# Local attention of a two-layer network: aggregate one tile later, weights transposed instead of multiplied by a diagonal, 1/Z applied after the sum

### What does this kernel compute?

```python
x_n = x_flat / jnp.maximum(n, NORM_EPS)                 # unit vectors, 96 channels
sims = jnp.einsum('bpc,bpwc->bpw', x_n, x_n[:, idx_w, :])
sims = jnp.where(valid[None], sims, NEG)
top_sim, top_idx = jax.lax.top_k(sims, 8)
wts = jax.nn.softmax(top_sim, axis=-1)
feats = x_flat[jnp.arange(B)[:, None, None], idx_g]     # idx_g: the pixels of top_idx
agg = jnp.einsum('bpk,bpkc->bpc', wts, feats)
enhanced = agg + x_ln
```

### What does the change do?

Four things are edited, all in the attention loop of TensorE and VectorE.

- The loop runs two rounds past the last tile, and the aggregate and what follows it belong to tile t-2. TensorE's round t becomes: similarities of t, aggregate of t-2, keys of t, weights of t-1, turn of the aggregate of t-2. VectorE's: search and replacement of t, scaling of t-2, copy of t-1, 1/Z of t, add of t-2.
- The weights are turned by transposes with the identity (line 828) instead of f32 matmuls with `diag`; `diag` is gone.
- The aggregate is summed the other way round: the turned weights are the stationary operand, so queries come out on the partitions (line 809). VectorE multiplies by 1/Z while it takes this out of PSUM into the tile `agg` (line 1090), and one more transpose turns it (line 835) into bank 7, columns 128 to 255, from where the add reads it. 1/Z has three buffers instead of two.
- The two similarity matmuls of a tile come first, then its two masks (lines 793 and 797), where before each half had its mask right behind it.

```diff
-                for t in range(TILES + 1):
+                def sims(t):
...
+                    for hf in range(2):
+                        mm(PS[:, 2 * (t % 2) + hf, 0:KEYS // 2], tb("query", t, C),
+                           xn_img[:, ky + 10 * hf:ky + 10 * hf + 10, kx:kx + KEY_X], start=True, stop=False,
+                           skip_group_check=True)
+                    for hf in range(2):
+                        last = mm(PS[:, 2 * (t % 2) + hf, 0:KEYS // 2], MQ[:, :],
+                                  MK[:, mask + hf * KEYS // 2:mask + (hf + 1) * KEYS // 2], start=False, stop=True,
+                                  skip_group_check=True)
+                    last.then_inc(s_ready.sem, 1)
+
+                def aggregate(t):
+
+                    pe.wait_ge(wt_sb.sem, wt_sb.at(b, t + 1))
+                    pe.wait_ge(kt_sb.sem, kt_sb.at(b, t + 1))
+                    if t >= 1:
+                        pe.wait_ge(enh_ready.sem, enh_ready.at(b, t))
+                    for k in range(NKC):
+                        last = mm(PS[:, 7, 0:C], tb("wtsT", t, KC)[:, k * 128:(k + 1) * 128],
+                                  tb("keysT", t, KC)[:, k * C:(k + 1) * C], start=(k == 0), stop=(k == NKC - 1))
+                    last.then_inc(agg_psum.sem, 1)
...
+                def turn_weights(t):
+
+                    pe.wait_ge(wts_ready.sem, wts_ready.at(b, t + 1))
+                    if t >= 1:
+                        pe.wait_ge(wt_sb.sem, wt_sb.at(b, t))
+                    for k in range(NKC):
+                        last = nc.tensor.transpose(PS[0:KC, 4 + k // 4, (k % 4) * 128:(k % 4) * 128 + 128],
+                                                   tb("wts", t)[:, k * KC:(k + 1) * KC], ident)
+                    last.then_inc(wt_psum.sem, 1)
+
+                def turn_aggregate(t):
+
+                    pe.wait_ge(agg_sb.sem, agg_sb.at(b, t + 1))
+                    nc.tensor.transpose(PS[0:C, 7, 128:256], tb("agg", t)[:, 0:C], ident)\
+                        .then_inc(turned_psum.sem, 1)
+
+                for t in range(TILES + 2):
                     if t < TILES:
...
+                        sims(t)
+                    if t >= 2:
+                        aggregate(t - 2)
                     if t < TILES:
...
+                        turn_keys(t)
+                    if 1 <= t <= TILES:
+                        turn_weights(t - 1)
+                    if t >= 2:
+                        turn_aggregate(t - 2)
...
+                    if r >= 0:
+                        dve.wait_ge(agg_psum.sem, agg_psum.at(b, r + 1))
+                        dve.wait_ge(rz_ready.sem, rz_ready.at(b, r + 1))
                         if r >= 2:
-                            dve.wait_ge(agg_psum.sem, agg_psum.at(b, r - 1))
-                        v.tensor_copy(tb("wtsT", r, KC), PS[0:KC, 4:6, :].rearrange("p a n -> p (a n)")
+                            dve.wait_ge(turned_psum.sem, turned_psum.at(b, r - 1))
+                        v.tensor_scalar(tb("agg", r)[:, 0:C], PS[:, 7, 0:C], small(T_RZ + r % 3, 128), None, ALU.mult)\
+                            .then_inc(agg_sb.sem, 1)
...
```

More of the change, by code:

```diff
@@ L213, in build @@
         for name, width in [("query", 128), ("keys", KEYS), ("rest", KEYS), ("exp", KEYS), ("wts", KEYS),
-                            ("keysT", NKC * C), ("wtsT", NKC * 128), ("diag", 128)]:
+                            ("keysT", NKC * C), ("wtsT", NKC * 128), ("agg", 128)]:
             tile_at[name] = (at, width)
@@ L782, in _ @@
                 pe.wait_ge(lvar_ln.sem, lvar_ln.at(b))
-                for t in range(TILES + 1):
-                    if t < TILES:
[L785 to L810, removed]
-                    if t < TILES:
[L812 to L828, removed]
@@ new lines, in sims @@
+                def sims(t):
+                    i, j = divmod(t, NT_X)
+                    ky, kx = key_origin(i, j)
+                    mask = (kind(i, NT_Y) * 3 + kind(j, NT_X)) * KEYS
+                    pe.wait_ge(k_ready.sem, k_ready.at(b, t + 1))
+                    if t >= 2:
+                        pe.wait_ge(exp_ready.sem, exp_ready.at(b, t - 1))
+                        pe.wait_ge(rest_ready.sem, rest_ready.at(b, t - 1))
+                    for hf in range(2):
[7 more added lines that the diff above has]
+                    last.then_inc(s_ready.sem, 1)
@@ new lines, in turn_keys @@
+                def turn_keys(t):
+                    if t >= 1:
+                        pe.wait_ge(kt_sb.sem, kt_sb.at(b, t))
+                    for k in range(NKC):
+                        last = nc.tensor.transpose(PS[0:KC, 6, k * C:(k + 1) * C],
+                                                   tb("keys", t, C)[:, k * KC:(k + 1) * KC], w("ident", C, 0, C))
+                    last.then_inc(kt_psum.sem, 1)
+                def turn_weights(t):
+                    pe.wait_ge(wts_ready.sem, wts_ready.at(b, t + 1))
+                    if t >= 1:
+                        pe.wait_ge(wt_sb.sem, wt_sb.at(b, t))
+                    for k in range(NKC):
+                        last = nc.tensor.transpose(PS[0:KC, 4 + k // 4, (k % 4) * 128:(k % 4) * 128 + 128],
+                                                   tb("wts", t)[:, k * KC:(k + 1) * KC], ident)
+                    last.then_inc(wt_psum.sem, 1)
@@ L1052, in _ @@
                 xl_img = image(u(XL, L, C))
-                for t in range(TILES + 1):
+                for t in range(TILES + 2):
+                    r = t - 2
                     if t < TILES:
```

34 lines of the change are left out of this document (17 added, 17 removed).

### Where does the old version spend its time?

One profiled execution on the slowest core, in us unless ns is written; L12 is line 12 of the kernel. 1 busy time (PEld: TensorE's weight loads), 2 busy tenths in 40 slices (PEclk: granted clock), 3 DMA queues, 4 the chain that ended last, 5 costly groups with the idle time before them and its releaser, 6 DMA issues.

```text
span 5749.8 us, 53173 instructions
## 1 busy us (share of the span) xinstructions
PE 3981.1 (69%) x12984; PEld 1903.9 (33%) x12984; DVE 4640.6 (81%) x3901; ACT 3475.2 (60%) x3784; POOL 3865.7 (67%) x2948
## 2 busy tenths in 40 slices
PE   6766666668676666666867666666677766666667
PEld 4422222234442222222444222222244322222223
DVE  4499999994449999998444999999844499999984
ACT  3477777752447777775244777777524477777742
POOL 2189898980218989897021998998702199899870
PEclk8888898899888988989988898998998889899898
DMA  0121122210012212221001121222100112122110
GB/s 23 30 66 64 64 65 65 65 48 8 7 35 61 66 61 68 63 65 47 8 7 35 63 64 64 66 65 63 46 9 7 38 64 66 64 63 66 62 43 6
DMA packets 108690, 279.16 MB, mean 49 GB/s; under 512 B 21892, under 2 KB 21892, under 8 KB 107236
## 3 DMA queue, kind: packets, MB, share of 16 engines
q1 hardware_dynamic: 107908, 271.91, 15.5%
q10 hardware_dynamic: 448, 3.54, 0.2%
HBM read 262.39 MB, written 5.90 MB: 47 GB/s over the span
## 4 chain that ended last, share of the span: by engine, by line
DVE 33%; issue 31%; PE 26%; POOL 4%; ACT 4%; DVEq 1%; DMA 0%; POOLq 0%; ACTq 0%; SPq 0%
PE psum L746 14%; DVE work L1186 13%; DVE psum L1172 8%; PE psum L916 5%; DVE work L1133 3%; DVE work L1148 2%; POOL work L456 2%; PE psum L825 2%; DVE work L1196 1%; PE psum L794 1%; PE psum L898 1%; POOL work L475 1%; DVE work L1070 1%; DVE small L1060 1%; PE psum L881 1%
## 5 line engine op out<-in xcount | busy, mean ns | idle before, releaser
L456 POOL TENSOR_TENSOR work<-work 128x768 f32<-128x768 f32 x1152 | 2148.0, 1870 | 54.4 <-ACT work L665 54.4
L916 PE MATMUL psum<-work,packed_weights 128*128 128x512 f32 (+1 forms) x4608 | 1937.8, 549 | 94.1 <-DVE work L1157 46.9
L898 PE MATMUL psum<-b_c_split_rows,state_selectors 96*128 96x512 bf16 x3312 | 900.5, 357 | 1311.8 <-DVE work L1186 1238.3
L656 ACT ACTIVATE work<-work,neg_a 128x768 f32<-128x768 f32 x1152 | 1026.3, 929 | 1013.9 <-PE psum L916 1010.4
L1186 DVE TENSOR_TENSOR_SCAN work<-work,small,psum 128x768 f32<-128x768 f32 x768 | 1387.9, 1807 | 41.8
L475 POOL TENSOR_TENSOR work<-work,c_rows_spread 128x768 f32<-128x768 f32 x648 | 1175.5, 1814 | 120.3 <-DVE work L1186 117.3
L916 PEld LDWEIGHTS psum<-work,packed_weights 128*128 128x128 f32 x4608 | 888.4, 214 | 934.9 <-issue 822.2
L1172 DVE TENSOR_TENSOR psum<-work,psum 128x768 f32<-128x768 f32 x1152 | 1082.7, 940 | 43.4 <-PE psum L898 25.7
L665 ACT ACTIVATE work<-work,small,neg_a 128x768 f32<-128x768 f32 x1152 | 1077.0, 1015 | 7.4 <-DVE work L1148 2.3
L898 PEld LDWEIGHTS psum<-b_c_split_rows,state_selectors 96*128 96x128 bf16 x3312 | 227.1, 102 | 1929.7 <-DVE work L1186 1666.6
L1186 DVE TENSOR_TENSOR_SCAN work<-work,psum 128x768 f32<-128x768 f32 x384 | 670.9, 1747 | 9.1 <-ACT work L656 3.3
(11 more groups left out here) (138 smaller groups left out, 3821.6 us busy)
## 6 DMA issues: line engine op xcount, KB each, us to landing
c_rows_spread<-c_rows SPq DMA_DIRECT2D x1296, 192.0 KB, 3.3
b_c_split_rows<-work SPq DMA_DIRECT2D x48, 144.0 KB, 3.6
scan_input<-in_x SPq DMA_DIRECT2D x4, 864.0 KB, 6.5
out<-work ACTq DMA_DIRECT2D x4, 864.0 KB, 4.9
c_rows<-dt_and_c_rows SPq DMA_DIRECT2D x4, 576.0 KB, 5.0
work<-in_xpw SPq DMA_DIRECT2D x4, 258.0 KB, 2.7
packed_weights<-in_pack SPq DMA_DIRECT2D x1, 979.5 KB
b_c_split_rows<-in_masks SPq DMA_DIRECT2D x4, 236.2 KB
```

The costliest lines, as they stand in the source:

```text
L456: nc.gpsimd.tensor_tensor(ring(G, t), ring(G, t), u(UX[r % 2], PC), ALU.mult)\
L656: f(ring(A, t), u(DL[r % 2], PC), ACT.Exp, scale=NA[:, k:k + 1]).then_inc(a_ready.sem, 1)
L898: last = mm(PS[:, bank + c0 // 512, 0:cw], spread, PBC[:, 2 * which + s, at + c0:at + c0 + cw], start=True, stop=True)
L916: last = mm(PS[:, Y_BANK + c0 // 512, 0:cw], ident, ring(A, t)[:, c0:c0 + cw], start=(n == 0), stop=(n == NSTATE - 1), skip_group_check=True)
```

### What were the times without the change?

| | us |
|---|---|
| median of 3 runs (5742.38 to 5749.06) | 5746.82 |
| the profiled execution | 5751.57 |
| its span on the core | 5749.8 |
| busy in the span: VectorE | 4640.6 |
| busy: TensorE matmuls | 3981.1 |
| busy: GpSimd | 3865.7 |
| busy: ScalarE | 3475.2 |

### What did the forecast say?

Bound: one VectorE-TensorE loop passed once per tile, 5.63 us. With 3.9 per tile a stage takes 75.6 instead of 104.5; four save 115.6, giving 5636 profiled and 5631 as median, range 5615 to 5662.

### What happened to the run time?

Change in run time: -1.8%.

The changed kernel takes 5643.8 us (median of 4 runs, 5637.09 to 5655.3) where the kernel before, run beside it, takes 5747.94 (4 runs, 5742.38 to 5751.12). The ratio is 0.9822, with a 95% interval of 0.9806 to 0.9839: 104 us less, where 116 were forecast. The median lies 13 us above the forecast of 5631 and inside the range. The profiled execution took 5637.09, where the sum made 5636; but its parts did not all come as forecast, as the stages show.

A forecast was written before the change was run, and what follows sets the result against it.

The forecast's parts named there:

- The aggregate's wait and the new loop: Steady tile: the 1.0 us wait goes, copy and aggregate leave the VectorE-TensorE loop; 5.63 becomes 3.90 us.
- TensorE's own round: TensorE's work per steady tile: from 4.62 to 3.98 us, or 3.8 to 4.2 with the bounds.
- The two paths meet within 0.1 us: Before the turn: TensorE's work takes 2.37 us, VectorE's path through the scaling 2.47, so nearly equal.
- the 4.62: TensorE's own work per tile before the change: 5.63 us less the 1.01 wait for VectorE's copy.
- The 0.6 for the weights: Turning weights by five transposes instead of five f32 matmuls saves TensorE 0.6 us per tile, between 0.5 and 0.7.
- rival 2: Aggregate's 128-column loads cannot hide: 0.75 us more per tile, 39 us more in all, 5670; chance 7%.
- The order of the masks: Similarities with both masks after both matmuls: 1.45 us instead of 1.59, saving 0.14 per tile.
- Start and end of a stage: Each stage: 8.2 us from first search to tile 2's, and 8.9 from last search to last add.
- Then 15 tiles at 3.9: From tile 2's search on, 15 tiles of a stage at the steady 3.9 us, within a 75.6 us stage.
- The first batch: First batch's stage: the 3.9 us its slow clock adds were kept before and after the change.
- rival 1: More transposes drop TensorE's clock to 1.2 GHz in the steady part: round 7.1 us, about 5825 total; chance 6%.

The follow-up runs named there:

- The lag alone: Kernel before with only the aggregate moved to tile t-2; diag, f32 matmuls and mask order as before: 5684.44 us, ratio 0.9886.
- the kernel without the lag: Changed kernel with aggregate, scaling, turn and add moved back to tile t-1; transposes, late 1/Z and mask order stay: 5930.36 us, ratio 1.0312.

### Why was the prediction right, and where it was not?

**The aggregate's wait and the new loop: right.** Line 809 waits for VectorE nowhere in the stretch, and the time between searches went from 5.63 to 3.92, where 3.90 was forecast. Term by term: search to scaling 1.65 as forecast; scaling and gap 0.37 for 0.34; turn 0.19 for 0.27; similarities to their end 1.53 for 1.45; to the next search 0.18 for 0.19. The misses of 0.08 up and down are one boundary, drawn in two places: counted as the prediction did, by the chain above, the turn takes 0.26 and the similarities 1.43. Line 835 waits for line 1090, as named. The lag alone brings 52 us by the stages and 64 by the medians; all the rest without it costs 182 (5930.36 against 5748.61 beside it).

**TensorE's own round: mis-sized.** The term of 3.98 us, from which "The two paths meet within 0.1 us" follows, was 0.37 too long: TensorE needs 3.61 (the turn in the next round), and VectorE's loop is the bound alone. The bounds were too narrow as well: with those that the prediction gives for each term its sum is 3.6 to 4.4, not 3.8 to 4.2. By the starts of the groups, with the turn at its place (3.64), the largest misses are two. The similarities save 0.29 and not 0.14 (1.67 before, 1.38 where nothing waits). And the 4.62 that it starts from counts 0.58 for the keys, up to where line 815's duration ends and the wait begins, while the next group follows 0.41 behind them where nothing waits. The aggregate goes the other way, 0.02 longer and not 0.1 shorter. It did not hurt the forecast, because the longer path happened to have the right length, and that is luck. But it hid that the last transpose, waiting for the scaling, still costs some 0.3 in each tile. The wait was put at under 0.2; the profile shows 0.2 (3.0 us in 14 tiles), and that is not what it is worth. The 0.6 for the weights was right in size (0.56), and half of it lay beside the loop, for the same reason.

**The aggregate's loads, rival 2: fell.** Ten passes of line 809 start to end in 1.35, the same as line 808; the next group starts 1.19 behind.

**The order of the masks: under-sized as an edit.** The prediction booked 0.14 for it, and by the chain, as it counted, 0.16 went (1.59 to 1.43); taking it back costs 0.30.

**Start and end of a stage: the step that failed.** "Then 15 tiles at 3.9" let the full clock stand from tile 2 on. The range did allow up to 6 us for starts and ends at the slow clock, over four stages; it came to more. Tile 2 to tile 3 takes 6.2 instead of 3.9 (2.3 more), tile 2's search comes 0.35 late, the end takes 0.2 to 0.3 more, and one tile of each stage takes 4.26 (0.3 to 0.4 more); with 0.02 on each of the others, a stage is 79.2 and not 75.6. The 0.35 is the similarities of tile 2: the prediction gave them 2.2 at the slow clock (1504.3 to 1506.5), where its own factor of 1.8 makes 2.6 of 1.45, and they take 2.65 (1462.53 to 1465.18). Before, tile 2's round was as short as the later ones in all batches but the first; now TensorE has less work ahead of it and runs it at the low clock. Three added matmuls take 1.7 to 2.0 off that round, and with the weights by matmuls it is at 1.00 in three of the four batches.

**The first batch: also missed.** The 3.9 us which its slow clock added before were kept on both sides; after, it takes 78.9 and is no slower than the others. That gave 4 us back of the 14 (four times 3.6) that starts, ends and the single tile missed. So the stages came to 105.2 instead of 115.6, as the medians did (104). That the profiled execution nevertheless met its 5636 is due to 9.2 us less outside the stages. Nothing was edited there, and it is within the scatter of the twelve kernels: luck.

**The clock, rival 1: did not happen, but was nearer than it looked.** The steady stretches past the start of all four stages stand at 1.00. The argument against it, that the waits go, is what the runs support: the same transposes with two waits per round left in (0.66 and 0.41 us) stay at 0.50 and lose 182 us against before. They support it and do not prove it, since the order of the round differs too.

### What carries over to other kernels?

When a chain of waits goes round a loop from one engine to another, move one link a tile back, and then cost the new loop and each engine's own round separately: they rarely are the same length, and the shorter one is free time for the next edit. A chain that names one engine alone proves no bound, since a short wait can hide behind modelled ends; moving the waiting instruction behind the next independent work tests it (stages of 74.3 against 79.2 us here). Work that is cut from TensorE at the start of a stage can come back as a later rise of its clock, so the first tiles are forecast from windows with the clock in them, not by the steady pace.

### What did the runs show of the hardware that was not expected?

- The clock stayed at 0.50 over whole stages of the kernel without the lag, with TensorE busy for 110.21 of 127.00 us, and fell back to 0.50 after matmuls had raised it. Matmuls in place of five of its transposes bring 1.00 for much of a stage, and in a round without waits 26 transposes keep 1.00.
- Two bf16 mask matmuls between and behind f32 matmuls cost 0.30 us more per tile than the same two behind both.
- A 128x128 multiplication of VectorE in SBUF takes 0.29 us alone; begun while GpSimd subtracts in SBUF, it ended 0.08 after that in all 63 cases of the kernel with the lag alone.
- In each batch the same tile has 0.30 us of idle time on VectorE ahead of line 1083, put down to no other engine. The row of the first batch stands below; its cause was not tried.

```profile
105.59 0.74 DVE L1083 MATCH_REPLACE8 work<-small,psum 128x560 f32<-128x560 f32 x1 [0.30 <-issue]
```
